# A ring of three scaled-input buffers that the residual is read from, in a Mamba layer kernel

### Which function is being tuned?

```python
h = x.reshape(b, pn * nv, dm)
xz = h @ in_proj_w.T + in_proj_b;  xi, z = split(xz)
xi = silu(causal_conv4(xi) + conv_b)                  # per feature
dt, B, C = split(xi @ x_proj_w.T)
delta = softplus(dt @ dt_proj_w.T + dt_proj_b);  A = -exp(A_log)
state = exp(delta * A) * state + delta * xi * B       # over 2048 tokens, 16 states x 512 features
y = (sum_n(state * C) + xi * Dp) * silu(z)
h = layer_norm(h + y @ out_proj_w.T)                  # h is the scaled input: the residual
h = layer_norm(h + relu(h @ ffn1_w.T + ffn1_b) @ ffn2_w.T + ffn2_b)
out = x + layer_norm(h) + x_normalized
```

### Which lines change?

`xn` gets a third buffer, and chunk c uses buffer c mod 3. `out_proj` transposes the residual from `xn` itself and waits for `xn_set`. `keep_xres`, its target `xres` and its semaphore are gone. `scale_x` waits, in place of the copy, for the input projection of chunk c-3 (`front_mm`) and for its output projection (`back_mm`).

```diff
--- before.py
+++ after.py
@@ -47,6 +47,7 @@
 BURSTS = NS // GROUP - 1
 LAG = 5
 NH = 3
+NX = 3
 EPS = 1e-5
 C0 = 32
 LN_SET = "natural_log_exp_and_others"
@@ -120,7 +121,7 @@
 
         xt = sb("xt", [P, Q, DM])
         coef = sb("coef", [P, BATCH, 4])
-        xn = sb("xn", [P, 2, FB, T])
+        xn = sb("xn", [P, NX, FB, T])
         xi = sb("xi", [P, JB, KC - 1 + T])
         u = sb("u", [P, 2, JB, T])
         sz = sb("sz", [P, 2, JB, T])
@@ -140,7 +141,6 @@
         carry = sb("carry", [P, NS, JB])
         y = sb("y", [P, 2, QV, DI])
 
-        xres = sb("xres", [P, FB, T])
         st = sb("st", [P, 3, Q, 6])
         mv = sb("mv", [P, 3, Q, 2])
         rs = sb("rs", [P, 3, Q])
@@ -172,7 +172,7 @@
         ctx_set = sem("ctx_set")
         xn_set, xi_set, tap_set, conv_step, z_set, silu_set = (
             sem(n) for n in ("xn_set", "xi_set", "tap_set", "conv_step", "z_set", "silu_set"))
-        xd_set, cs_set, xres_set, nrm_set = sem("xd_set"), sem("cs_set"), sem("xres_set"), sem("nrm_set")
+        xd_set, cs_set, nrm_set = sem("xd_set"), sem("cs_set"), sem("nrm_set")
         dt_set, sp_set = sem("dt_set"), sem("sp_set")
         bb_in, b_stored = [sem(f"bb_in{k}") for k in range(NBB)], sem("b_stored")
         du_set, dbu_set = sem("du_set"), sem("dbu_set")
@@ -473,7 +473,7 @@
                 if f == 0:
                     bank_free("front", g, c)
                 j = g - G_XI
-                mm = pe.matmul(bank("front", g), w_in[:, f, j * P:(j + 1) * P], xn[:, par(c), f, :],
+                mm = pe.matmul(bank("front", g), w_in[:, f, j * P:(j + 1) * P], xn[:, number(c) % NX, f, :],
                                start=(f == 0), stop=(f == FB - 1))
                 if f == FB - 1:
                     mm.then_inc(front_mm, 1)
@@ -574,7 +574,7 @@
                 g, r = q // 2, q % 2
                 if r == 0 and half == 0:
                     wait(pe, gated, c, Q, Q)
-                    wait(pe, xres_set, c, FB, FB)
+                    wait(pe, xn_set, c, FB, FB)
                     bank_free("back", K_OUT + g, c)
                 dst = back_bank(K_OUT + g)
                 for j in (2 * half, 2 * half + 1):
@@ -582,7 +582,7 @@
                               start=(j == 0), stop=False)
                 if half == 1:
                     for f in range(FB):
-                        mm = pe.matmul(dst[:, r * DM + f * P:r * DM + (f + 1) * P], xres[:, f, q * P:(q + 1) * P],
+                        mm = pe.matmul(dst[:, r * DM + f * P:r * DM + (f + 1) * P], xn[:, number(c) % NX, f, q * P:(q + 1) * P],
                                        ident, is_transpose=True, start=False, stop=(f == FB - 1))
                     if r == 1:
                         mm.then_inc(back_mm, 1)
@@ -718,16 +718,11 @@
 
             def scale_x(c, f):
                 wait(act, front_mm, c, GF, G_XT + f + 1)
-                wait(act, xres_set, after(c, -2), FB, FB)
+                wait(act, front_mm, after(c, -NX), GF, G_Z + JB)
+                wait(act, back_mm, after(c, -NX), GB, K_N1T)
                 k = coef[:, seq_of(c), :]
-                act.activation(xn[:, par(c), f, :], bank("early", G_XT + f), ACT.Identity,
+                act.activation(xn[:, number(c) % NX, f, :], bank("early", G_XT + f), ACT.Identity,
                                scale=k[:, 0:1], bias=k[:, 1:2]).then_inc(xn_set, 1)
-
-            def keep_xres(c, f):
-
-                wait(act, back_mm, after(c, -1), GB, K_N1T)
-                wait(act, xn_set, c, FB, FB)
-                act.activation(xres[:, f, :], xn[:, par(c), f, :], ACT.Identity).then_inc(xres_set, 1)
 
             def set_context(c):
 
@@ -919,7 +914,6 @@
                     if s % 4 == 0 and n < 0 and "back" in parts:
                         scale_last_tile(after(c, -1), NS + n)
                     if s == 25 and "scan" in parts: flush_first(c)
-                    if s in (37, 39) and "scan" in parts: keep_xres(c, (s - 37) // 2)
                     if "end" in parts: end_step(after(c, -2), s, "front" not in parts)
                     if "back" in parts: back_step(after(c, -1), s)
                     if "front" in parts: front_step(after(c, 1), s)
```

### Where does the old version spend its time?

The page is one execution under the profiler, slowest core; times in us unless marked ns, Lnnn a source line. Parts: engine busy times, 40 slices in busy tenths (PEclk is TensorE's granted clock), DMA queues, the critical chain, the costliest instruction groups (busy, mean ns, idle before and its releaser), DMA issues.

```text
span 8312.3 us, 122937 instructions
## 1 busy us (share of the span) xinstructions
PE 7059.2 (85%) x39336; PEld 5065.6 (61%) x39336; DVE 7343.8 (88%) x9056; ACT 6336.9 (76%) x9556; POOL 6591.7 (79%) x6212
## 2 busy tenths in 40 slices
PE   5888888888888888888888888888888888888886
PEld 4566566666666666666665666666666666666655
DVE  5998998988988988988989989889889889889896
ACT  1778778778778778778777787787787787787874
POOL 1788888888878878888888888888788788888886
PEclk8899999999999999999999999999999999999998
DMA  6111111111111111111111111111111111111111
GB/s 190 43 44 51 48 44 51 48 43 51 48 43 49 46 47 48 44 50 48 45 49 48 43 50 48 43 50 48 43 49 45 47 48 44 49 48 45 49 45 32
DMA packets 489046, 416.05 MB, mean 50 GB/s; under 512 B 288834, under 2 KB 355779, under 8 KB 488404
## 3 DMA queue, kind: packets, MB, share of 16 engines
q1 hardware_dynamic: 488404, 408.19, 17.0%
HBM read 372.45 MB, written 35.65 MB: 49 GB/s over the span
## 4 chain that ended last, share of the span: by engine, by line
PE 27%; DVE 25%; issue 24%; ACT 18%; POOL 4%; DMA 1%; DVEq 1%; SPq 0%; ACTq 0%; POOLq 0%
DVE h L1116 11%; PE ps L519 7%; DVE y L1129 6%; PE ps L524 5%; ACT ps L806 4%; POOL dbu L954 3%; PE ps L601 3%; PE ps L581 2%; PE ps L476 2%; ACT hs L824 2%; ACT hs L817 2%; DVE st L1167 2%; DVE ps L1103 2%; PE ps L614 2%; DVE v L1103 1%
## 5 line engine op out<-in xcount | busy, mean ns | idle before, releaser
L954 POOL TENSOR_TENSOR dbu<-du,bb 128x512 f32<-128x512 f32 x4096 | 5155.0, 1276 | 1303.9 <-DVE h L1116 1294.0
L1116 DVE TENSOR_TENSOR_SCAN h<-ps,carry,dbu 128x512 f32<-128x512 f32 x3072 | 3834.5, 1270 | 450.5 <-ACT ps L806 303.3
L806 ACT ACTIVATE ps<-delta,a_neg 128x512 f32<-128x512 f32 x4096 | 2808.2, 690 | 1312.3 <-DVE h L1116 1302.5
L519 PEld LDWEIGHTS ps<-cst,h 128*128 128x128 f32 x16384 | 1997.7, 148 | 2394.3 <-issue 712.6
L519 PE MATMUL ps<-cst,h 128*128 128x128 f32 x16384 | 2670.6, 289 | 901.6 <-DVE y L1129 433.8
L1129 DVE SCALAR_TENSOR_TENSOR y<-ps,cs,y 128x512 f32<-128x512 f32 x1920 | 1397.5, 728 | 127.8 <-PE ps L519 126.5
L1116 DVE TENSOR_TENSOR_SCAN h<-ps,dbu 128x512 f32<-128x512 f32 x1024 | 1215.9, 1210 | 202.4 <-ACT ps L806 158.6
L524 PE MATMUL ps<-cst,hs 128*128 128x128 f32 x8192 | 1289.3, 289 | 51.3 <-ACT nrm L844 30.5
L476 PE MATMUL ps<-xn,w_in 128*128 128x512 f32 x2048 | 1131.0, 637 | 183.1 <-DVE v L1103 147.6
L524 PEld LDWEIGHTS ps<-cst,hs 128*128 128x128 f32 x8192 | 1032.3, 151 | 86.0 <-issue 84.7
L824 ACT ACTIVATE hs<-ps,cs 128x512 f32<-128x512 f32 x1024 | 690.4, 674 | 118.7 <-PE ps L519 118.5
(11 more groups left out here) (108 smaller groups left out, 7237.7 us busy)
## 6 DMA issues: line engine op xcount, KB each, us to landing
bb<-b_rows SPq DMA_DIRECT2D x1024, 256.0 KB, 3.1
xt<-in_x SPq DMA_DIRECT2D x64, 512.0 KB, 4.3
ff<-in_x SPq DMA_DIRECT2D x128, 256.0 KB, 4.0
out<-xt SPq DMA_DIRECT2D x128, 256.0 KB, 4.2
u<-in_x SPq DMA_DIRECT2D x8, 2048.0 KB, 8.1
sz<-in_x SPq DMA_DIRECT2D x8, 2048.0 KB, 10.9
b_rows<-xd SPq DMA_DIRECT2D x64, 32.0 KB, 3.2
w_in<-in_win_t SPq DMA_DIRECT2D x1, 1024.0 KB
```

Of the source, the lines that this page charges most:

```text
L519: mm = pe.transpose(turned_bank(i)[:, j * P:(j + 1) * P], state(c, n)[:, j, q * P:(q + 1) * P], ident)
L806: act.activation(decay_bank(s), delta[:, par(c), j, :], ACT.Exp, scale=a_neg[:, j, n:n + 1]).then_inc(da_set, 1)
L954: pool.tensor_tensor(dbu[:, n % 2, j, :], du[:, j, :], bb[:, a % NBB, :], ALU.mult).then_inc(dbu_set, 1)
L1116: dve.tensor_tensor_scan(state(c, n)[:, j, :], decay_bank(s), dbu[:, n % 2, j, :], 0.0 if at_start(c) else carry[:, n, j:j + 1], ALU.mult, ...
```

### What were the times without the change?

| what | value |
|---|---|
| time, median of 3 runs (range) | 8311.52 us (8310.77 to 8315.86) |
| profiled execution: time / span | 8314.13 / 8312.3 us |
| VectorE (DVE) busy | 7343.8 us, 88% |
| TensorE (PE) busy | 7059.2 us, 85% |
| GpSimd (POOL) busy | 6591.7 us, 79% |
| ScalarE (ACT) busy | 6336.9 us, 76% |
| granted TensorE clock, mean | 0.939 of full |
| chain that ended last | PE 27%, DVE 25%, issue 24%, ACT 18%, POOL 4% |

### What was predicted before the run?

The prediction took VectorE's scan, busy 88% of the span, to set the pace. It expected the freed copies to bring likeliest 0.03 us a chunk, 2 us in all, for 8309 us, range 8288 to 8318.

### Did it help?

Change in run time: -0.4%.

| | before | after |
|---|---|---|
| time, median of 14 runs each (range) | 8317.59 us (8290.83 to 8329.6) | 8285.39 us (8281.04 to 8288.68) |
| ratio, 95% interval | | 0.996, 0.9953 to 0.9968 |
| profiled execution: time / span | 8314.13 / 8312.3 us | 8286.27 / 8284.5 us |
| ScalarE busy | 6336.9 us | 6280.7 us |
| TensorE busy | 7059.2 us | 7003.2 us |

The kernel is faster by 0.4%, 32 us. TensorE, whose matmuls keep their number and their order, is busy for 56 us less, and its granted clock is higher.

What follows compares the result with a forecast made beforehand.

Steps and rivals of the forecast that it cites:

- the likeliest outcome no change: Whole kernel: time within 0.2% of before, chance 0.68; faster by over 0.2% had 0.24, slower 0.08.
- The copies sit on the engine with more room, and neither delays a scan where it stands.: ScalarE busy 76%, VectorE 88%; VectorE runs without a gap from 4158.23 to 4164.33, across both copies.
- The freed ScalarE time turns into a longer wait for GpSimd's factors.: After the copies: 1.23 us freed per chunk, 78.6 us in all, lengthens ScalarE's 0.62 us idle time before the normalization.
- A gain has to come from VectorE's gaps behind ScalarE's backlog, at most 0.4 us a chunk and likelier 0.03.: Elsewhere in ScalarE's backlog: VectorE gaps of 0.16 and 0.24 us could shrink; likelier 0.03 us a chunk, 2 us in all.
- the upper end of this step, 8286 us: If every chunk gave back 0.4 us in VectorE's gaps: 64 x 0.4 = 26 us, or 8286 us.
- One chunk stood for all 64.: Timelines of one chunk, 31, were read; its gaps of 0.16 and 0.24 us were multiplied by 64.
- The added wait ahead of each scaling might cost up to 17 us.: ScalarE, a third wait ahead of each of 128 scalings: 0.13 us each, 17 us, 8328 us where decays are late.

### Why was the prediction wrong?

The prediction was 8309 us, within 8288 to 8318, with the likeliest outcome no change. The kernel took 8285.39 us against 8317.59 before, ratio 0.996 (0.9953 to 0.9968). The main cause: without the first of the two copies, ScalarE hands a PSUM bank back to TensorE 0.5 us sooner and TensorE pauses 1.48 instead of 2.00 us. In the periods that begin an image (15 of the 60 compared) it then works at full clock where it mostly worked at half: just after the pause half clock went from 12 periods to none, and in the feed-forward 27 us later from 10 to one. Those 15 periods became 1.53 us shorter each, 23 of the 28 us between the two traces.

- *The copies sit on the engine with more room, and neither delays a scan where it stands.* This held. In the chunk that was read, VectorE's gaps of 1.93 and 0.16 us and the 6.27 us between them were the same after the change.
- *The freed ScalarE time turns into a longer wait for GpSimd's factors.* This held as well, but in part only: in the chunk that was read that wait went from 0.62 to 0.78 us, and two new waits for scans took 0.20 and 0.48 us. Nor were 78.6 us freed: the instruction behind a copy starts 0.52 us after the copy's start, and ScalarE's busy time fell by 56 us.
- *A gain has to come from VectorE's gaps behind ScalarE's backlog, at most 0.4 us a chunk and likelier 0.03.* This is the step that failed: the gain was 32 us, and the gap of 0.16 us that was to shrink stayed. It took "no scan waits for the copy" for "nothing that matters waits for it" and followed ScalarE's output to VectorE alone. Between the two copies stood a scaling that TensorE was waiting for. Its delay cost nothing as a delay; it cost through TensorE's clock. That the upper end of this step, 8286 us, lies next to the measured 8285.39 is chance. The ring kernel with the first copy put back alone took 8318.29 us, the one with the second put back alone 8281.36 us: the same 0.61 us of ScalarE work a chunk costs the whole gain ahead of that scaling and nothing behind it.
- *One chunk stood for all 64.* The chunk that was read was the last of an image; the loss sat in the periods that begin an image. Before the change these came as 125.0 to 125.1 us nine times, 122.7 twice; no gap of 0.16 us explains such a jump, and it stood in the trace of the kernel before.
- *The added wait ahead of each scaling might cost up to 17 us.* It cost nothing that can be seen: with ring, waits and both copies together the kernel took 8318.99 us, 1.0007 of before (0.9998 to 1.0016, which leaves room for 13 us at most). With the second copy alone, the kernel with the ring's waits took 8281.36 us, the one with two buffers and moved copies 8283.08.
- *The ring was not needed for the gain.* With two buffers and both copies, moved behind the scaling in ScalarE's order, the kernel took 8283.08 us, beside 8285.39 with the ring and 8281.36 with the ring and the second copy.

That the clock is the link and not the delay by itself is shown by periods that had the copy and the delay but the full clock in both places: two in the kernel before, and nine over the three kernels with the first copy. All took 122.7 us, as after the change. The Trainium skill, "TensorE: Matmul & The Clock Gate", section "What's actually happening", has the clock in two states, set by how busy the array has been recently; the traces agree: every granted clock in them is 0.5 or 1.0 of full. The same page, section "HAM oscillation — how this bites in real kernels", tells of pauses between bursts after which the array works at half rate. The traces agree in kind, and not in every period: after the pause with the first copy in place, 2.00 us where TensorE came to it at full clock, the clock was at half in 33 of 45 periods that begin an image, over three kernels; without that copy, in 2 of 45.

Which of the periods with the longer pause get the half clock goes with a small shift. Each has an earlier stretch at half clock. Where that began 11.05 to 11.12 us after the start of the period (12 of the 45), the clock was full after the pause; where it began at 11.22 us or later (33), it was at half. So a period is not at half clock by the longer pause alone. Where it began between 11.19 and 11.38 us, all 25 periods with the first copy in its old place had half clock both after the pause and in the feed-forward, and all 11 without it there had it at neither. So the copy decides only together with that position, which no run set on purpose.

The copy is not behind every fall of the clock either. In three of the 15 periods before the change the clock was at half already from 72.7 us on, 1.5 us ahead of the first copy, and stayed there until 79.6. After the change three periods had it at half from nearly the same point, but it was back at full by 76.2 us, and they took 122.7 us.

Why a shift of 0.1 us decides stays open. In two periods of the kernel before, one at half clock after the pause and one at full, TensorE was busy 2.02 and 2.04 us of the 5.9 us up to the end of the pause. Nor was it tried whether the late half clock follows from the early one; the two came together in nine of 15 periods before the change, the early one without the late in three and the late without the early in one. The 5 us in the other periods go with slightly fewer half-clock stretches in the feed-forward there too (38 of 45 before, 36 after), but were not traced further.

### What carries over to other kernels?

An operation that delays no scan can still cost, if it stretches a pause of TensorE as here: follow what it holds up to every engine, and compare the granted clock there in fast and slow periods of the same trace. List the lengths of all periods before reading one of them; here the jumps between a few fixed values went with the clock. And before adding a buffer to be rid of a small copy, move the copy behind whatever another engine is waiting for: here one changed pair of step numbers gave the whole gain.

### What did the runs show of the hardware?

- A stretch of 3.4 us at half clock cost 1.6 us of the period when it fell in the feed-forward, where TensorE is busy 3.40 of 3.40 us even at full clock: periods that begin an image took 125.0 us with half clock both after the pause and in the feed-forward, and 123.4 with the first alone. That first one cost 0.7 us (122.7 without either).
- It cost nothing 39 us into the period: after the change, chunk 16 had half clock at 38.4 to 41.8 us and chunk 24 had not, and both took 122.7 us.
- The mean granted clock of every run parts the kernels as their times do. With the first copy in its old place it was 0.939 to 0.945 in 43 runs (21 of the kernel before, 22 of the ring with that copy), which took 8303.53 to 8326.32 us; without it there, 0.946 to 0.949 in 24 runs of 8279.67 to 8290.99 us. Among the 21 runs of the kernel before, the fastest had 0.944 and the slowest 0.941. (Of the 14 runs of the kernel before in the result, one of which took 8290.83 us, only the profiled one has its clock on record, 0.939.)
- The runs of the kernel before also spread more, over 39 us in 14 runs against 8 us for the kernel after; in the other kernels the spread does not follow the copy so clearly (13 and 16 us in 11 runs with the first copy, 5 and 11 us in 5 runs without). Only one execution of each kernel was traced.
